# Reordering the front of the context attention: statistics, values, norms

**Profiler page.** One profiled execution on the slowest core, in us unless ns is written; L12 is line 12 of the kernel. 1 busy time (PEld: TensorE's weight loads), 2 busy tenths in 40 slices (PEclk: granted clock), 3 DMA queues, 4 the chain that ended last, 5 costly groups with the idle time before them and its releaser, 6 DMA issues.

```text
span 2736.4 us, 32350 instructions
## 1 busy us (share of the span) xinstructions
PE 2497.5 (91%) x12000; PEld 1862.2 (68%) x12004; DVE 1470.3 (54%) x2807; ACT 1338.6 (49%) x2219; POOL 277.2 (10%) x217
## 2 busy tenths in 40 slices
PE   3699999999956678888999999999999999999999
PEld 2355555655533455556888888888888888888887
DVE  5555555545388656664565555444444444444444
ACT  2355555545357454444655444444444444444444
POOL 4111010100023244430000000000000000000000
PEclk9699999999978789999999999999999999999999
DMA  2000000000010000002000000000000000000000
GB/s 89 0 1 1 1 1 1 1 1 1 1 32 1 18 18 2 2 1 51 8 12 12 12 12 12 12 12 12 12 12 12 12 12 16 13 12 1 9 24 31
DMA packets 48288, 33.94 MB, mean 12 GB/s; under 512 B 22736, under 2 KB 43652, under 8 KB 48004
## 3 DMA queue, kind: packets, MB, share of 16 engines
q1 hardware_dynamic: 48132, 31.87, 4.1%
HBM read 27.26 MB, written 4.19 MB: 11 GB/s over the span
## 4 chain that ended last, share of the span: by engine, by line
PE 53%; DVE 0%; DMA 0%; ACT 0%; issue 0%; DVEq 0%
PE psum L2266 26%; PE psum L2281 18%; PE psum L2283 9%; PE psum L2241 0%; PE psum L1020 0%; DMA first<-in_L_ffn_W_dram 0%; PE psum L2249 0%; ACT WS L2169 0%; DVE X L2107 0%; DVE X L2113 0%; DVE ZE L1010 0%; DVE zT_lo L2045 0%; ACT zT_hi L2174 0%; DVE WS L2032 0%; ACT hF L2201 0%; ACT GT L2180 0%
## 5 line engine op out<-in xcount | busy, mean ns | idle before, releaser
L2281 PE MATMUL psum<-WS,hS_hi 128*128 128x512 f32 x2048 | 748.8, 399 | 0.0
L2201 ACT ACTIVATE hF<-psum,b 128x512 f32<-128x512 f32 x512 | 352.8, 689 | 727.8 <-PE psum L2266 727.7
L2083 DVE TENSOR_TENSOR hS_lo<-hF,hS_hi 128x512 fp32r<-128x512 f32 x512 | 348.4, 690 | 665.6 <-ACT hS_hi L2204 665.1
L2266 PE MATMUL psum<-zT_hi,WS 128*128 128x512 f32 x2048 | 643.2, 395 | 2.5 <-DVE zT_lo L2045 2.5
L2283 PE MATMUL psum<-WS,hS_lo 128*128 128x256 f32 x2048 | 573.0, 280 | 0.0
L2281 PEld LDWEIGHTS psum<-WS,hS_hi 128*128 128x128 f32 x2048 | 384.3, 188 | 99.8 <-DVE X L2113 10.1
L2283 PEld LDWEIGHTS psum<-WS,hS_lo 128*128 128x128 f32 x2048 | 386.1, 189 | 21.3
L2266 PEld LDWEIGHTS psum<-zT_hi,WS 128*128 128x128 f32 x2048 | 349.2, 188 | 70.4 <-issue 2.8
L2204 ACT ACTIVATE hS_hi<-psum,b 128x512 fp32r<-128x512 f32 x512 | 349.1, 682 | 0.0
L2266 PE MATMUL psum<-zT_lo,WS 128*128 128x512 f32 x1024 | 319.9, 393 | 0.0
L888 PE MATMUL psum<-PR,V 128*65 128x512 f32 (+1 forms) x576 | 295.0, 593 | 0.0
(11 more groups left out here) (331 smaller groups left out, 2985.1 us busy)
## 6 DMA issues: line engine op xcount, KB each, us to landing
first<-in_L_ffn_W_dram SPq DMA_DIRECT2D x64, 256.0 KB, 2.7
X<-in_x_dram SPq DMA_DIRECT2D x4, 1024.0 KB, 11.5
out_dram<-X SPq DMA_DIRECT2D x8, 512.0 KB, 2.9
QB<-RW SPq DMA_DIRECT2D x128, 0.5 KB, 1.7
b<-in_L_ffn_b_dram SPq DMA_DIRECT2D x1, 1024.0 KB, 5.8
H<-in_L_ffn_w_down_dram SPq DMA_DIRECT2D x1, 704.0 KB, 6.6
H<-in_L_ffn_w_gate_dram SPq DMA_DIRECT2D x1, 640.0 KB, 4.3
H<-in_L_ffn_w_up_dram SPq DMA_DIRECT2D x1, 640.0 KB, 5.5
```

The lines of the kernel that those rows point to most:

```text
L2083: dve.tensor_tensor(hS["lo"][:, m % NH, :], hF[:, m % 2, :], f32(hS["hi"][:, m % NH, :]), ALU.subtract).then_inc(s["hs"], 1)
L2201: act.activation(hF[:, m % 2, :], bank[4 + m % 2][:], ACT.Gelu_apprx_tanh, bias=bias)
L2266: i = pe.matmul(bank[4 + m % 2][:], w1(x, e % 2, kk, f), zT[y][:, kk, c * CH:(c + 1) * CH], start=j == 0, stop=j == 5)
L2281: pe.matmul(bank[t].rearrange("p (x d) -> p x d", x=2), hS["hi"][:, m % NH, t * P:(t + 1) * P], w2_both(e % 2, f), start=f == 0, stop=False)
```

**Old kernel.**

| what | value |
|---|---|
| time, median of 3 runs | 2741.07 us (2739.92 to 2742.2) |
| profiled execution | 2738.09 us |
| its span | 2736.4 us |
| PE, DVE, ACT, POOL busy | 91%, 54%, 49%, 10% |
| chain that ended last, share of PE | 53% |

**Reference program.**

```python
x = x + L1_xattn(layernorm(x), ctx_768)          # 16 heads, keys and values from a context of 77 rows
q = query @ Wq + bq                              # query = layernorm(x)
k = key_value @ Wk + bk;  v = key_value @ Wv + bv
attn = softmax(clip(q k^T * scale, -1e4, 1e4))   # NaN check over all of attn
x = x + (attn v) @ Wo + bo
```

**Modification.** Three things: the last operation of a batch's statistics itself signals that they are there (before, DVE waited for it and then signalled); on DVE and PE the order of the front is another (second statistics behind z of the first chunks, values taken out ahead of the next low parts, projection 1 and the values ahead of turning chunk 2); on ACT z of a chunk goes ahead of the high part of the chunk before it. `x_stats` has other callers too, which get the new signal.

```diff
-def norm_stats(dve, link, rows, ntiles, width, tile_of, mean, var, raw, tmp):
+def norm_stats(dve, link, rows, ntiles, width, tile_of, mean, var, raw, tmp, done=None):
...
-    link(dve.scalar_tensor_tensor(var, var, 1.0 / width, tmp[0:rows, 0:ntiles], ALU.mult, ALU.add))
+    last = dve.scalar_tensor_tensor(var, var, 1.0 / width, tmp[0:rows, 0:ntiles], ALU.mult, ALU.add)
+    if done is None:
+        link(last)
+    else:
+        last.then_inc(done, 1)
...
-               k.bnraw[:, sl], k.bntmp[:, sl])
-    dve.sem_inc(s_stat, 1)
+               k.bnraw[:, sl], k.bntmp[:, sl], s_stat)
...
             x_stats(k, dve, link, s["stat"], 0)
-            x_stats(k, dve, link, s["stat"], 1)
+            split_w(0, "q")
+            split_w(1, "k")
             dve.wait_ge(s["rstd"], 1)
             for n in range(2):
                 z_chunk(k, dve, ZD[:, n], n, s["zd"])
-            split_w(0, "q")
-            split_w(1, "k")
+            x_stats(k, dve, link, s["stat"], 1)
             dve.wait_ge(s["small"], 4 * 16)
...
+            split_z(0)
             offsets(1)
-            split_z(0)
+            split_z(1)
             split_w(2, "v")
-            split_z(1)
             x_stats(k, dve, link, s["stat"], 2)
+            keep_v()
             split_z(2)
             offsets(2)
             x_stats(k, dve, link, s["stat"], 3)
-            keep_v()
             split_z(3)
...
             for n in range(1, NCH):
+                if n + 2 < NCH:
+                    z(n + 2)
                 if n + 1 < NCH:
                     split_z(n + 1)
-                if n + 2 < NCH:
-                    z(n + 2)
                 keep_q(n)
...
             project_k()
-            for n in range(1, NCH):
+            project(1)
+            project_v()
+            turn_z(2)
+            for n in range(2, NCH):
                 if n + 1 < NCH:
                     turn_z(n + 1)
                 project(n)
-                if n == 1:
-                    project_v()
```

**Effect.** New time over old: 1.0037, so close to no change.

The changed kernel took 2750.56 us (median of 6 runs, 2747.07 to 2753.59), the kernel before 2739.99 us beside it (6 runs): a ratio of 1.0037, 95% interval 1.0025 to 1.005. That is 10.6 us more by the medians, 7 to 14 us by the interval; the forecast of 2744.0 us lies 4.0 us above this median of before, and its own sum is 3.0 us.

What follows compares the result with a forecast made beforehand. Before the first scores PE waits for a chain through the small engines, its start held by POOL's reload. Terms 2.2 + 1.3 + 1 - 1.5 = 3.0 us slower gave 2744.0 us, range 2739.0 to 2748.5.

Steps and rivals of the forecast that it cites:

- POOL holds the first inverse root, not DVE: Front's begin: POOL's 7.18 us idle, ended by issue, is its own reload, left alone, so z still starts at 922.49.
- a free POOL: Case at the front's begin: were POOL not reloading, z would start near 918.7 and the time be about 2739 us.
- The second statistics ahead of the first low part: Between z and the first low part: some 3.9 us of statistics make projection 0 start 2.2 us late.
- ACT's later start: After the second inverse root, POOL fills V and VB before ACT keeps q: 1 us added.
- values taken out earlier save about 1 us: On PE in the front: values taken out earlier save about 1 us of its wait for their banks.
- the clock, named as the way to slower: PE's projections: strongest way to clearly slower, a low clock giving 2748 us; slower overall had chance 0.23.
- PE's longer idle stretches: Reason given for the low clock: PE's longer idle stretches keep it low for more of the projections, 2748 us.
- Norms ahead of high parts: Later in the front: norms put 2.06 us before each high part, 1 to 1.5 us more by projections 3 and 4.
- The signal: Statistics: signalling by the last operation saves about 0.1 us a time, mostly off the path, 0.5 to 1 us in all.

**Why the prediction was wrong.**

The prediction said 2744.0 us in a range of 2739.0 to 2748.5, most likely within 0.2%; the kernel took 2750.56 us, 0.37% more than before. Its mechanism at the front's begin was right. Its sum was too small, by two steps above all: it had no term for PE's clock, and it counted the moved values as a gain where the order that moved with them lost time.

**The main cause.** Two of the new orders caused the loss, and in the traces two thirds of it behind z are multiplications that take longer (4.27 of 6.26 us), not waits. On DVE, the second statistics stand between z and the first low part, for which PE waits; on PE, chunk 2 is turned only behind the values. With both put back and the rest of the change kept, the kernel took 2739.10 us, 0.9986 of before (0.9971 to 1.0000), and the front 67.10 us instead of 76.25. With DVE's early order alone put back it took 2741.43 us (front 73.13), with PE's alone 2745.37 us (front 72.92). Which of the two is the larger is not settled: the times point to DVE's, the fronts call them equal, and the intervals of the ratios (0.9999 to 1.0018 and 1.0007 to 1.0028) overlap. The times fell by more than the fronts each time (11.5 us against 9.2 with both put back); that part is not placed.

**POOL holds the first inverse root, not DVE: right.** The prediction took 7.18 us of issue on POOL for POOL's own change of configuration, which the new order leaves alone. When POOL was made to do that change in an idle stretch of the stage before, the first root started 0.16 us after the variance, z began 6.27 us after the front's begin instead of 11.18, and the otherwise unchanged new kernel came down from 2750.56 to 2740.37 us. An earlier z was blocked there. The Trainium skill, "GPSIMD Engine Reference", section 2.1, says that the first call after newly loaded code pays a load of about 6 us that no instruction in the profile shows. The trace agrees in kind; here it was 6.9 to 8.7 us ahead of the first ordinary operation behind an all-reduce.

By an estimate, the new order would not gain ahead of projection 0 with a free POOL either. The prediction said that z would then start near 918.7, 6.3 us after the front's begin, and the time be about 2739 us. Both came near (6.27 us, 2740.37 us), the time in part by luck, since the front was still 72.09 us long, 3.2 more than before. Projection 0 began 14.14 us after the front's begin. By the rows of the kernel before, its old order with a free POOL would start z when the second variance is there, 8.1 us after the begin, and projection 0 5.86 us later, near 14 us as well. No run has the old order with POOL switched earlier.

**The second statistics ahead of the first low part: right.** Forecast were 2.2 us; from z to projection 0 it took 7.87 us instead of 5.86, 2.01 more, and exactly 7.87 in all four kernels with that order and 5.86 or 5.87 in all four without it. Projection 0 started 3.1 us later against the front's begin, because POOL's issue happened to last 8.25 us instead of 7.18; it lasted 7.24 to 8.70 in five other kernels, in either order, so this 1.07 us is no part of the change.

**ACT's later start: wrong.** The prediction added 1 us for the fills on POOL that ACT waits for. ACT took projection 0 out 3.72 us after its start instead of 3.02, but from projection 0 to projection 1 it took 9.53 us instead of 9.47. What PE waits for in this stretch is ACT taking out the second key values (0.79 us), and ahead of those ACT itself stood idle for 1.72 us until PE had made them: the later start is off the path.

**A step that failed: "values taken out earlier save about 1 us".** The prediction priced the moved values by the wait that they save and left out what moved with them, turning chunk 2. The wait was there in the kernel before,

```profile
944.92 0.61 PE L1816 MATMUL psum<-Wv_hi,CxT_hi 128*77 128x256 f32 x2 [0.97 <-DVE V L1563]
```

and is gone in the changed kernel, where the value products got 0.56 us shorter (8.69 us from their first to the next turn before, 8.13 after, at a granted clock of 0.71 instead of 0.80). But from that turn to projection 2 it took 4.34 us instead of 1.62: two chunks are turned there, and the low part of chunk 2, which the kernel before had ready 10 us ahead of projection 2, starts only after its turn. From the first value product to projection 2 it was 12.47 us instead of 10.31, 2.16 lost where 1 was to be gained; with PE's order put back alone it was 9.21. The turn is in part only moved: it took 0.86 us between projections 0 and 1 before, where PE now waits 0.79 us for ACT's key values.

**The step that failed most: the clock, named as the way to slower, not in the sum.** The prediction priced a low clock at 2748 us and gave it no term. The lower clock is in several of the pieces named here, so this is a second way to cut the same time. From z to the first high part of q the front took 65.07 us instead of 58.81. Of these 6.26 us, 4.27 are the same 196 multiplications taking longer (54.16 us instead of 49.89), at a mean granted clock of 0.75 instead of 0.80, and 1.99 are PE standing still, as much as the second statistics alone cost ahead of projection 0; PE's other waits cancel out. The largest piece is projection 1: 5.23 us at a granted clock of 0.51, near the lower level of 1.2 GHz, instead of 2.89 us at 1.00, 2.34 us. In the four kernels with the new order on PE it took 5.07 to 5.23 us, in the four with the old one 2.87 to 4.61 (4.61 with the signal alone). With both orders put back the multiplications took 48.84 us at 0.82.

The prediction's reason, PE's longer idle stretches, is not shown. With DVE's order alone put back PE stood still no longer than before (8.91 us against 8.92), and the multiplications still took 52.59 us, at 0.76. What sets the clock in this stretch stays open.

**Norms ahead of high parts: the size came out by luck.** Forecast were 1 to 1.5 us by projections 3 and 4, as high parts that come later. From projection 2 to projection 3 it was 1.27 us more, but PE did not stand still there in either kernel; the granted clock was 0.60 instead of 0.81. From there to q it took 1.58 us less, of which 1.08 are multiplications at a clock of 0.93 instead of 0.87 and 0.50 shorter waits. With ACT's order alone put back the kernel took 2748.15 us and the front 75.43: nearly no difference.

**The signal: no loss shown, no gain shown.** Alone it gave 2742.03 us (ratio 1.0013, 1.0003 to 1.0024) with a front of 68.60 us, and what its trace has more than before's lies behind the front; the kernel with both orders put back has it too and is not slower. The 0.5 to 1 us that the prediction took off for it did not appear.

The front's pieces are 1.07 (POOL's issue) + 2.01 (second statistics) + 0.06 (projection 0 to 1) + 2.34 (projection 1) + 2.16 (values to projection 2) + 1.27 - 1.58 (from there to q). They make 7.33 us, against 3.0 forecast for the whole change. The measured difference is 7 to 14 us by its interval; the part above 7.33 is not placed.

**What to carry to other kernels.**

Before an operation is moved ahead, read what ends its consumer's idle time: where that is "issue" on the consumer's own engine, an earlier operand brings nothing, and whatever was pushed back to make room is lost. Check the name, too: in two of the eight traces the profile puts the end of POOL's issue down to the variance, which had been complete for more than 4 us. When one piece of PE's work is moved, move in your mind the whole chain behind it: a turn, a high part and a low part need other PE work to hide behind; laid open, they took 4.34 us here, two turns included. Before a longer stretch is called a wait, split it into the busy and the idle time of PE for the same number of multiplications: here two thirds of it were slower multiplications. A POOL that has to switch between kinds of operations can do it in an idle stretch with one small operation of the kind to come.

**What the runs showed of the hardware.**

- On POOL, going from ordinary arithmetic to the all-reduce at the end of the stage before shows as 5.8 to 6.3 us of issue. The first arithmetic behind that all-reduce starts after 6.9 to 8.7 us of POOL's idle time, the subtraction behind the second all-reduce after 6.7 to 7.5 us. Fills and selects ran in between without it: in the kernel with POOL switched earlier the fill at 868.56, right behind the all-reduce, started at once, the addition behind it at 875.63. Ahead of the second all-reduce POOL waits 17 us and more for DVE, so no such time can be told apart there.
- The length of that time varies between kernels with the same code around it, from 7.18 to 8.70 us at the front's begin, and a chain that starts there inherits it.
- The same products of projection 1 took between 2.87 and 5.23 us in the eight traces, at granted clocks of 1.00 and 0.51, and the 196 multiplications from z to q between 48.84 and 54.79 us, at mean clocks of 0.82 and 0.72.
